# Vision tower layer on 8 cores: projection weights in one transfer, wider weight rows, orders laid anew

## The chip, the cores and the metric

One Trainium2 chip, all 8 of its cores, one launch. Each core computes 8 of 64 images and holds its own copy of every weight; the cores don't exchange anything. The metric is the time of the whole execution on the device in microseconds (us), that of the slowest core.

The engines of a core, by their names in the profile: PE is TensorE's matmul, PEld its weight load, DVE is VectorE, ACT is ScalarE, POOL is GpSimd, SP is SyncE, which here issues all transfers.

## The reference

Three stages follow each other on 64 images of 3 x 96 x 96, all in float32:

```python
# tokens: 36 patches of 768 pixels per image
z = _layernorm(patches, ln1_g, ln1_b)
z = jnp.einsum('bnp,pe->bne', z, W_proj) + b_proj
z = _layernorm(z, ln2_g, ln2_b)
z = jnp.concatenate([cls, z], axis=1) + pos_emb      # 37 tokens of 256
# layer one: attention with 16 heads, post-norm
h = _layernorm(z + attention(z, Wq, Wk, Wv, Wo), axis=-1)
# layer two: attention without output projection, plus experts
gate = jax.nn.softmax(x @ W_gate + b_gate, axis=-1)
top_g, top_i = jax.lax.top_k(gate, TOP_K)            # 2 of 8
moe = sum of combine[e] * (x @ W_experts[e] + b_experts[e])
out = _layernorm(h + attention(h, W_qkv) + moe, axis=-1)
```

## The kernel before

A core's 8 images are 296 tokens of 37 per image. They lie in three tiles of 2, 3 and 3 images (74, 111 and 111 rows). The pixels of a tile are `xt[t]`, one row of 3 KB for each token.

**The head.** The first norm is folded into the projection. PE turns a tile's pixels by six transposes (`turn_pixels(t)`), ACT evicts three of the results with the norm's gain (`turned_pixels(t)`) and DVE the other three (`pixels_rest(t)`). PE multiplies them by the projection weights `wp` in two halves of three matmuls: `embed_first(t)` and `embed_rest(t)`. Tile 0 carries two rows more, from which the correction row `gc` is made (`projected_rows` on ACT); `gc` also holds the bias row `bp`. Mean and deviation of the pixels come from DVE (`pixel_stats`, `pixel_mean`) and POOL (`deviation`, a square root); `turn_stats(t)` on PE turns them, and `shift(t)` adds the correction. DVE and POOL then normalize the result to `h` (`projected_stats`, `projected_mean`, `centred`, `inverse_root(1, t)`, `tokens`), and PE turns it by `turn_tokens(t)`. Before the data is there PE runs idle matmuls (`keep_warm`).

**The loads.** SP issues them one after the other in the order of the code. `wp` comes in two halves (`WP_PARTS = 2`), each with 128 rows of 3 KB, one ahead of the pixels of tile 1 and one behind them. `embed_first(0)` waits for the first half, `embed_rest(0)` for the second. `wa` holds the weights for queries, keys, values and the output of layer one in one tile of 8 KB per partition; the first three come in 256 rows of 3 KB, those of the output in 256 rows of 1 KB. `wb`, the weights of layer two, come in 128 rows of 6 KB, and the experts `we` in 128 rows of 16 KB.

**Attention.** For each of 4 pairs of images in each layer (units u = 0 to 7): `scores(u)` on PE, `less_max(u)` on DVE, `exps(u)` on ACT, `turn_probs(u)` on PE, `turned_probs(u)` on ACT, `outputs(u)` on PE, `divide(u)` on DVE, which writes `osb`. `turn_values(u)` on PE and `block_values(u)` on DVE lay out the values. Projections are `keys_in`, `queries_in` and `values_in`, with batches 0 and 1 for layer one and 2 and 3 for layer two. In layer two SP sends `osb` on to `arow` by transfers (`put_rows(p)`).

**Experts.** `choose(t)` on DVE and `weigh(t)` on POOL make the weights `comb`. `experts(t, pair)` on PE computes two experts of a tile; half of the results is added by DVE (`add_experts`), half is scaled by ACT (`scale_experts`) and added up by POOL (`add_scaled`). DVE joins the sums (`add_offsets`, `add_side`, `add_attended`), `finish(t)` takes the statistics of the last norm, POOL the root (`inverse_root(3, t)`), and DVE writes the result (`last_normed(t)`), which SP stores. ACT rounds the experts' weights (`round_experts`) and POOL forms what rounding left (`experts_rest`, `tokens_rest`).

**What sets the order.** Each engine has one list of calls, written out by hand one below the other at the end of its block, and works through it strictly in that order. Between engines there are semaphores. PSUM has eight banks of fixed use; `take(b, ...)` lets PE wait until the reader of a bank's last content is done.

Of the kernel before, what the change touches and what calls it, by code (L numbers as in the profile page):

```python
# [18 lines left out]
P = 128  # L19
# [5 lines left out]
D = 256  # L25
# [17 lines left out]
WP_PARTS = 2  # L43
# [32 lines left out]
def vit_layer(nc, a):  # L76
    with ExitStack() as ctx:
# [18 lines left out]
        wa = sb("wa", [P, DC, 4 * D])  # L96
# [143 lines left out]
        def _(sp):  # L240
# [10 lines left out]
            sp.dma_start(gc[EXT + 2:XR, :], a["bp"]).then_inc(in_bp, 16)  # L251
            projection(0)
            pixels(1)
            projection(1)
            pixels(2)
            sp.dma_start(rows[:, :, :], a["rows"]).then_inc(in_rows, 16)
            sp.dma_start(wa[:, :, 0:3 * D], a["wa"][:, :, 0:3 * D]).then_inc(in_wa, 16)
            sp.dma_start(late[:, :], a["late"]).then_inc(in_late, 16)
            sp.dma_start(wa[:, :, 3 * D:], a["wa"][:, :, 3 * D:]).then_inc(in_wo, 16)
# [28 lines left out]
        def _(pool):  # L288
# [98 lines left out]
            ones_in()  # L387
# [5 lines left out]
            inverse_root(1, 1)  # L393
            inverse_root(1, 2)
            experts_rest(0)
            experts_rest(1)
            residual_bias(0)
            residual_bias(1)
            residual_bias(2)
# [3 lines left out]
            experts_rest(3)  # L403
# [3 lines left out]
            tokens_rest(1)  # L407
            add_scaled(0, 0)
            tokens_rest(2)
            weigh(1)  # L410
            weigh(2)
            add_scaled(0, 2)
            inverse_root(3, 0)
            add_scaled(1, 0)
# [7 lines left out]
        def _(act):  # L422
# [153 lines left out]
            round_tokens(0)  # L576
            exps(3)
            keys(2)
            turned_outputs(2)
            queries(2)  # L580
# [5 lines left out]
            scale_experts(0, 0)  # L586
            turned_weights(0)
            turned_normed(2)
            round_tokens(1)
            gate_exps(1)  # L590
            exps(4)
            values(3)
            round_tokens(2)
# [3 lines left out]
            gate_exps(2)  # L597
            exps(5)
            turned_probs(5)
            turned_weights(1)  # L600
            scale_experts(0, 2)
            exps(6)
            turned_probs(6)
            exps(7)
            scale_experts(1, 0)
            scale_experts(1, 2)
            turned_probs(7)
            turned_weights(2)
# [4 lines left out]
        def _(pe):  # L613
# [37 lines left out]
            def embed_rest(t):  # L651

                m = XWIDE[t]
                if t == 0:
                    pe.wait_ge(in_wp[1], 16)
# [6 lines left out]
            def turn_stats(t):  # L662

                m = ROWS[t]
                take(KX, row_sb, t + 1)
                pe.wait_ge(neg_made, t + 1)
                pe.wait_ge(std_made, t + 1)
                pe.transpose(bank(KX)[0:XR, 0:m], pack[0:m, t, :], ident[0:m, 0:m]).then_inc(row_ps, 1)
# [112 lines left out]
            def project(t):  # L781
# [5 lines left out]
                for i in range(DC):  # L787
                    last = pe.matmul(bank(KX)[0:m, 0:D], aT[:, i, ROW0[t]:ROW0[t] + m], wa[:, i, 3 * D:4 * D], start=(i == 0), stop=(i == DC - 1))  # L788
# [58 lines left out]
            keep_warm(1)  # L847
            keep_warm(2)
# [17 lines left out]
            keys_in(0)  # L866
            queries_in(0)
            turn_tokens(1)
# [16 lines left out]
            outputs(1)  # L885
            turn_probs(2)
            turn_values(3)
# [21 lines left out]
            offsets(0)  # L909
            values_in(3)  # L910
            turn_probs(4)
# [13 lines left out]
            experts(0, 3)  # L925
            scores(7)
# [9 lines left out]
            turn_weights(2)  # L936
# [9 lines left out]
        def _(dve):  # L946
# [224 lines left out]
            pixel_stats(0)  # L1171
            projection_rows()
            pixel_mean(0)
            pixels_rest(0)
            pixel_stats(1)
# [160 lines left out]
```

## Time and profile before

| | |
|---|---|
| median of 3 runs | 94.63 us (94.51 to 94.70) |
| the profiled execution | 94.49 us, span of its slowest core (core 2) 92.9 us |
| spans of the 8 cores | 91.3 to 92.9 us |
| busy in that span | PE 79.1 us (85%), DVE 59.9, ACT 37.8, POOL 37.7 |
| loaded | 6.22 MB per core |

The span goes from the first to the last instruction of a core; the execution's own time has some 1.6 us more around it. Times in a trace count from the start of that core's span. A busy time counts only work, not waiting; an engine that is not busy costs nothing unless another one waits for it. So the chain of waits is read beside the busy times.

### The profile page before, as it was taken

Reading aid. Unit: us, or ns where it says so; the run is one execution under the profiler, and the core shown is the slowest. Engines: PE = TensorE matmul, PEld = TensorE weight load, DVE = VectorE, ACT = ScalarE, POOL = GpSimd, SP = SyncE. Lnnn points to the kernel's source line nnn. Section 1 sums busy time; section 2 is a strip of 40 time slices with the busy share of each in tenths; the row PEclk is TensorE's granted clock in tenths of the full one; section 3 lists DMA queues with packets and bytes.
Section 4 is the critical chain, followed back from the end, with each engine's and each line's share of the span. In section 5 each row is a group of like instructions: output and inputs, shape, how many; then the busy total and the mean of one; then the engine's idle time right before and its main releaser. Section 6 shows DMA issues by size and latency. Waiting matters only on the chain.

```text
span 92.9 us, 2415 instructions; the slowest of 8 cores (91.3 to 92.9 us)
## 1 busy us (share of the span) xinstructions
PE 79.1 (85%) x706; PEld 61.9 (67%) x706; DVE 59.9 (64%) x163; ACT 37.8 (41%) x97; POOL 37.7 (41%) x82
## 2 busy tenths in 40 slices
PE   3992899899899987999999899999979999998000
PEld 2881687567899866869776579985747777676000
DVE  4352439367666569795677855599898684766740
ACT  3311225012679976855531567534352615051000
POOL 2082043435273799419306441620470048047030
PEclk9999999999999999999999999999999999999985
DMA  1489999998400000000000000000001012002001
GB/s 16 136 182 255 237 230 332 425 395 300 180 4 0 4 7 0 0 0 7 0 0 7 4 0 0 0 0 7 0 0 30 20 31 56 6 14 71 0 0 49
DMA packets 2718, 6.98 MB, mean 75 GB/s; under 512 B 417, under 2 KB 1522, under 8 KB 2578
## 3 DMA queue, kind: packets, MB, share of 16 engines
q1 hardware_dynamic: 2706, 6.84, 25.4%
q8 instruction: 6, 0.10, 0.5%
q14 instruction: 6, 0.05, 0.2%
HBM read 6.22 MB, written 0.31 MB: 70 GB/s over the span
## 4 chain that ended last, share of the span: by engine, by line
PE 45%; DVE 18%; issue 13%; POOL 9%; DMA 7%; ACT 1%; DVEq 1%; SPq 1%; POOLq 1%; ACTq 0%
PE ps L716 12%; DMA wp<-in_wp 7%; POOL side L385 5%; PE ps L649 5%; PE ps L763 4%; PE ps L777 4%; PE ps L658 4%; PE ps L737 3%; POOL rstd L325 2%; PE ps L686 2%; PE ps L751 2%; DVE vbd L1035 2%; PE ps L788 2%; DVE kz L1024 2%; PE ps L679 2%
## 5 line engine op out<-in xcount | busy, mean ns | idle before, releaser
L352 POOL TENSOR_TENSOR we_lo<-we,we_hi 128x512 fp32r<-128x512 f32 x8 | 10.0, 1277 | 4.5 <-ACT we_hi L494 4.5
L322 POOL TENSOR_SCALAR var_eps<-mv 111x1 f32<-111x1 f32 (+1 forms) x6 | 1.1, 191 | 17.5 <-DVE mv L1157 12.8
L716 PE MATMUL ps<-tT,wb 128*128 128x74 f32 (+1 forms) x48 | 8.0, 316 | 0.2
L716 PE MATMUL ps<-hT,wa 128*128 128x74 f32 (+1 forms) x48 | 7.8, 315 | 0.1
L716 PEld LDWEIGHTS ps<-hT,wa 128*128 128x128 f32 x48 | 7.3, 191 | 0.7 <-issue 0.7
L716 PEld LDWEIGHTS ps<-tT,wb 128*128 128x128 f32 x48 | 7.2, 191 | 0.7 <-issue 0.7
L520 ACT ACTIVATE scaled<-ps,comb 111x256 f32<-111x256 f32 (+1 forms) x12 | 5.0, 465 | 6.2 <-PE ps L824 6.2
L824 PE MATMUL ps<-we_hi,tT_hi 128*111 128x512 f32 (+1 forms) x22 | 7.5, 421 | 0.0
L463 ACT ACTIVATE prob<-prob 101x592 f32<-101x592 f32 x8 | 5.5, 693 | 4.0 <-DVE prob L1047 4.0
L824 PE MATMUL ps<-we_hi,tT_lo 128*111 128x512 f32 (+1 forms) x22 | 6.9, 394 | 0.0
L824 PE MATMUL ps<-we_lo,tT_hi 128*111 128x512 f32 (+1 forms) x22 | 6.9, 393 | 0.0
L1045 DVE TENSOR_REDUCE mx<-ps 101x16 f32<-101x592 f32 x8 | 6.2, 772 | 1.0 <-PE ps L751 1.0
L1035 DVE TENSOR_TENSOR vbd<-ps,cst 111x512 f32<-111x512 f32 x8 | 5.5, 683 | 2.1 <-PE ps L737 2.1
L1047 DVE TENSOR_TENSOR prob<-ps,mx 101x592 f32<-101x592 f32 x8 | 6.2, 776 | 0.8
L952 DVE BATCH_NORM_STATS2 stat<-xt 111x6 f32<-111x384 f32 (+1 forms) x6 | 3.1, 550 | 5.7 <-DMA xt<-in_xt 5.7
L530 ACT ACTIVATE xT<-ps,cst 128x111 f32<-128x111 f32 (+1 forms) x9 | 2.4, 342 | 10.0 <-PE ps L632 10.0
L763 PE MATMUL ps<-perm,prob 101*111 101x101 f32 x48 | 6.3, 267 | 0.0
L649 PE MATMUL ps<-wp,xT 128*111 128x256 f32 (+1 forms) x18 | 4.6, 390 | 2.0 <-DMA wp<-in_wp 1.8
L777 PEld LDWEIGHTS ps<-vbd,pT 111*37 111x37 f32 (+1 forms) x192 | 4.8, 114 | 2.2 <-issue 1.8
L469 ACT ACTIVATE pT<-ps 111x444 f32<-111x444 f32 x8 | 4.3, 542 | 4.5 <-PE ps L763 4.4
L751 PE MATMUL ps<-kz,qT 64*64 64x148 f32 (+1 forms) x128 | 5.8, 295 | 0.4 <-DVE kz L1024 0.3
L777 PE MATMUL ps<-vbd,pT 111*37 111x51 f32 (+1 forms) x192 | 5.6, 207 | 0.5 <-DVE osb L1058 0.5
(119 smaller groups left out, 169.9 us busy)
## 6 DMA issues: line engine op xcount, KB each, us to landing
we<-in_we SPq DMA_DIRECT2D x1, 2048.0 KB, 15.8
wp<-in_wp SPq DMA_DIRECT2D x2, 384.0 KB, 7.6
wa<-in_wa SPq DMA_DIRECT2D x1, 768.0 KB, 11.8
wb<-in_wb SPq DMA_DIRECT2D x1, 768.0 KB, 17.3
xt<-in_xt SPq DMA_DIRECT2D x2, 336.0 KB, 8.7
rows<-in_rows SPq DMA_DIRECT2D x1, 336.0 KB, 10.8
wa<-in_wa SPq DMA_DIRECT2D x1, 256.0 KB, 11.1
arow<-osb SPq DMA_DIRECT2D x8, 32.0 KB
```

What stands on the lines that cost most here:

```text
L352: pool.tensor_tensor(we_lo[:, i, cut], we[:, i, cut], we_hi[:, i, cut].bitcast(F32), ALU.subtract).then_inc(welo_made, 1)
L463: act.activation(p8, p8, ACT.Exp, scale=float(HD) ** -0.5).then_inc(exp_made, 1)
L520: act.activation(scaled[0:m, q, k, :], bank(EXPERT[pair % 2])[0:m, k * D:(k + 1) * D], ACT.Copy, scale=comb[0:m, t, e:e + 1]).then_inc(sca ...
L649: pe.matmul(bank(EMBED[t])[0:m, 0:D], xT[t][:, f, 0:m], wp[:, f, :], start=(f == 0), stop=False)
L716: last = pe.matmul(bank(to)[:, c * (n1 - n0):(c + 1) * (n1 - n0)], w[:, i, j * D + c * P:j * D + (c + 1) * P], src[:, i, n0:n1], start=(i ...
L751: last = pe.matmul(bank(SCORES + r)[AT * i:AT * i + m, c * KW:(c + 1) * KW], qT[GROUP * r:GROUP * (r + 1), c, n0:n0 + m], kz[GROUP * r:GRO ...
L763: last = pe.transpose(bank(PT)[0:FULL, b * PW:b * PW + LIVE], prob[:, u % 2, h0 * S:h0 * S + FULL], perm[:, :])
L777: last = pe.matmul(bank(O)[AT * i:AT * i + m, h0 * VW:(h0 + w) * VW], pT[0:w * S, u % 2, n0:n0 + m], vbd[0:w * S, 2 * p + i, h0 * VW:(h0 + ...
L824: last = pe.matmul(bank(b)[0:m, :], x[:, i, n0:n0 + m], w[:, i, 2 * pair * D:2 * (pair + 1) * D], start=(k == 0), stop=(k == len(terms) - 1))
L1035: dve.tensor_tensor(vbd[:, 2 * p:2 * p + 2, :].rearrange("p i (h v) -> p i h v", v=VW)[:, :, :, 0:HD], bank((QX, KX)[p % 2])[0:FULL, 0:2 * ...
L1045: dve.tensor_reduce(m16, score_banks(), AX.X, ALU.max).then_inc(max_made, 1)
L1047: dve.tensor_tensor(prob[:, u % 2, 0:PROBS].rearrange("p (g j k) -> p g j k", g=RG, k=S), score_banks(), m16.unsqueeze(3).to_broadcast([LI ...
```

## The change

`wp` comes in one transfer with 128 rows of 6 KB, ahead of the pixels of tiles 1 and 2. `bp` is issued behind the pixels of tile 2. `wa` holds only queries, keys and values and comes in 128 rows of 6 KB; the output weights have a tile `wo` of their own, with 128 rows of 2 KB. The lists of POOL, ACT, PE and DVE are laid in another order; no work is added or removed, and `turn_stats(0)` gets a wait for `cst`, as it now stands before the transposes that had it.

```diff
-WP_PARTS = 2
+WP_PARTS = 1
-        wa = sb("wa", [P, DC, 4 * D])
+        wa = sb("wa", [P, DC, 3 * D])
+        wo = sb("wo", [P, DC, D])
...
             pixels(0)
             sp.dma_start(cst[:, :], a["cst"]).then_inc(in_cst, 16)
-            sp.dma_start(gc[EXT + 2:XR, :], a["bp"]).then_inc(in_bp, 16)
             projection(0)
             pixels(1)
-            projection(1)
             pixels(2)
+            sp.dma_start(gc[EXT + 2:XR, :], a["bp"]).then_inc(in_bp, 16)
...
-            sp.dma_start(wa[:, :, 0:3 * D], a["wa"][:, :, 0:3 * D]).then_inc(in_wa, 16)
+            sp.dma_start(wa[:, :, :], a["wa"]).then_inc(in_wa, 16)
...
-            sp.dma_start(wa[:, :, 3 * D:], a["wa"][:, :, 3 * D:]).then_inc(in_wo, 16)
+            sp.dma_start(wo[:, :, :], a["wo"]).then_inc(in_wo, 16)
@@ POOL
-            ones_in()
             deviation(0)
...
             inverse_root(1, 1)
+            residual_bias(0)
+            residual_bias(1)
             inverse_root(1, 2)
+            ones_in()
+            residual_bias(2)
             experts_rest(0)
             experts_rest(1)
-            residual_bias(0)
-            residual_bias(1)
-            residual_bias(2)
...
-            experts_rest(3)
...
             tokens_rest(1)
+            experts_rest(3)
             add_scaled(0, 0)
+            weigh(1)
             tokens_rest(2)
-            weigh(1)
+            add_scaled(0, 2)
             weigh(2)
-            add_scaled(0, 2)
+            add_scaled(1, 0)
             inverse_root(3, 0)
-            add_scaled(1, 0)
@@ ACT
             turned_stats(0)
+            projected_rows()
+            turned_stats(1)
             turned_pixels(2)
-            turned_stats(1)
-            projected_rows()
...
+            round_experts(2)
             exps(1)
-            round_experts(2)
             turned_outputs(0)
             turned_probs(1)
+            round_experts(3)
             exps(2)
-            round_experts(3)
...
+            round_tokens(1)
             turned_weights(0)
+            exps(4)
             turned_normed(2)
@@ PE
             keep_warm(1)
+            turn_stats(0)
             keep_warm(2)
             turn_pixels(0)
             keep_warm(3)
             embed_first(0)
             turn_pixels(1)
-            turn_stats(0)
+            embed_rest(0)
+            turn_pixels(2)
             embed_first(1)
-            embed_rest(0)
             turn_stats(1)
-            turn_pixels(2)
             embed_rest(1)
...
+            turn_values(3)
             turn_probs(2)
-            turn_values(3)
...
+            turn_probs(4)
             values_in(3)
-            turn_probs(4)
...
             turn_values(6)
+            turn_values(7)
             experts(0, 2)
-            turn_weights(1)
             scores(6)
-            turn_values(7)
...
             experts(1, 0)
+            experts(1, 1)
+            outputs(6)
             offsets(1)
-            outputs(6)
-            experts(1, 1)
+            turn_weights(2)
             experts(1, 2)
@@ DVE
             pixel_stats(0)
+            pixel_mean(0)
             projection_rows()
-            pixel_mean(0)
...
+            block_values(1)
             divide(0)
-            block_values(1)
...
             less_max(5)
+            divide(4)
             block_values(6)
+            less_max(6)
             choose(2)
-            less_max(6)
+            add_experts(0, 3)
             block_values(7)
-            divide(4)
-            add_experts(0, 3)
+            add_side(0)
             divide(5)
+            add_attended(0)
+            finish(0)
             less_max(7)
-            add_side(0)
             divide(6)
-            add_attended(0)
             add_offsets(1)
-            finish(0)
...
             add_side(1)
+            divide(7)
             add_experts(1, 3)
-            divide(7)
             finish(1)
             add_offsets(2)
-            last_normed(1)
             add_experts(2, 2)
             add_side(2)
             add_attended(2)
+            last_normed(1)
             add_experts(2, 3)
```

## Rows read from the trace of the kernel before

**Rows 1.** The page, chain that ended last by line, as shares of the span.

```profile
PE ps L716 12%; DMA wp<-in_wp 7%; POOL side L385 5%; PE ps L649 5%; PE ps L763 4%; PE ps L777 4%; PE ps L658 4%; PE ps L737 3%; POOL rstd L325 2%; PE ps L686 2%; PE ps L751 2%; DVE vbd L1035 2%; PE ps L788 2%; DVE kz L1024 2%; PE ps L679 2%
```

**Rows 2.** Spans of the cores.

```profile
core 0: 91.8 us, clock 0.983
```

**Rows 3.** Timeline of core 0: start us, us, engine, line, operation.

```profile
8.18 1.51 PE L649 MATMUL ps<-wp,xT 128*98 128x256 f32 x6
```

**Rows 4.** Chain in order of time, core 2: start us, us, what.

```profile
1.94 0.33 SPq L251
2.31 6.45 DMA wp<-in_wp
...
9.00 1.51 PE ps L649 x6
10.51 0.47 PE ps L632 x3
11.06 0.36 ACT xT L530
...
11.56 1.52 PE ps L649 x6
...
16.40 0.34 issue
...
20.77 0.32 PE ps L686 x2
```

**Rows 5.** Stretches, core 2: PE, PEld, DVE, ACT, POOL busy; PEclk, DMA share, GB/s.

```profile
4.30:8.80 4.50, 2.92 (x17) 2.24 (x15) 2.19 (x9) 0.75 (x3) 2.69 (x14) 1.00 0.91 202
...
10.40:12.00 1.60, 1.36 (x10) 1.13 (x10) 1.34 (x4) 0.91 (x4) 0.07 (x1) 1.00 1.05 229
...
13.50:15.00 1.50, 1.50 (x13) 1.28 (x12) 1.50 (x5) 0.14 (x1) 0.00 (x0) 1.00 0.99 329
...
17.20:20.00 2.80, 2.80 (x14) 2.08 (x13) 1.65 (x5) 0.26 (x1) 1.10 (x4) 1.00 1.02 408
...
61.00:70.00 9.00, 8.34 (x127) 6.02 (x126) 7.97 (x22) 3.20 (x9) 2.81 (x7) 1.00 0.01 2
```

**Rows 6.** Timeline of the head, core 2: what each waited for stands in brackets.

```profile
3.18 0.43 SPq L246 DMA_DIRECT2D wp<-in_wp  x1
...
4.51 1.17 POOL L300 COPY vbd<-cst 111x16 f32<-111x16 f32 x8 [3.13 <-DMA cst<-in_cst]
...
6.60 0.70 POOL L335 TENSOR_TENSOR pack<-var_eps,half 74x2 f32<-74x2 f32 x1 [0.21 <-POOL var_eps L331]
...
7.80 0.60 SPq L260 DMA_DIRECT2D we<-in_we  x1
8.45 0.43 SPq L261 DMA_DIRECT2D wb<-in_wb  x1
...
10.45 1.02 DVE L952 BATCH_NORM_STATS2 stat<-xt 111x6 f32<-111x384 f32 x2 [2.90 <-DMA xt<-in_xt]
```

**Rows 7.** The tile wp, core 2: from issue to landing of its two transfers.

```profile
DMA to landing us min/median/max: 6.5/7.6/8.7
```

**Rows 8.** Issues of transfers, core 2: KB, us from issue to landing.

```profile
we<-in_we SPq DMA_DIRECT2D x1, 2048.0 KB, 15.8
...
wa<-in_wa SPq DMA_DIRECT2D x1, 768.0 KB, 11.8
wb<-in_wb SPq DMA_DIRECT2D x1, 768.0 KB, 17.3
```

**Rows 9.** Timeline, core 2, PE behind the head.

```profile
35.39 0.36 PE L686 MATMUL ps<-perm,osb 101*128 101x101 f32 x2 [0.50 <-DVE osb L1058]
...
69.08 0.71 PE L777 MATMUL ps<-vbd,pT 111*37 111x51 f32 x24 [0.54 <-DVE osb L1058]
```

**Rows 10.** Timeline, core 2, the close on DVE.

```profile
79.20 0.42 DVE L1129 TENSOR_TENSOR acc<-side,acc 111x256 f32<-111x256 f32 x1 [1.57 <-POOL side L385]
...
85.90 0.42 DVE L1129 TENSOR_TENSOR acc<-side,acc 111x256 f32<-111x256 f32 x1 [0.65 <-POOL side L385]
...
90.21 0.41 DVE L1162 TENSOR_SCALAR y<-y,mv,rstd 111x256 f32<-111x256 f32 x1 [1.16 <-POOL rstd L325]
```

More of the change, by code:

```diff
@@ L575, in _ @@
             turned_normed(0)
-            round_tokens(0)
             exps(3)
@@ L579, in _ @@
             turned_outputs(2)
+            round_tokens(0)
             queries(2)
@@ L586, in _ @@
             scale_experts(0, 0)
+            round_tokens(1)
             turned_weights(0)
+            exps(4)
             turned_normed(2)
-            round_tokens(1)
             gate_exps(1)
-            exps(4)
+            round_tokens(2)
             values(3)
-            round_tokens(2)
             keys(3)
@@ L596, in _ @@
             queries(3)
-            gate_exps(2)
             exps(5)
             turned_probs(5)
-            turned_weights(1)
+            gate_exps(2)
             scale_experts(0, 2)
@@ L603, in _ @@
             turned_probs(6)
+            turned_weights(1)
+            scale_experts(1, 0)
+            turned_weights(2)
             exps(7)
-            scale_experts(1, 0)
             scale_experts(1, 2)
             turned_probs(7)
-            turned_weights(2)
             scale_experts(2, 0)
@@ L654, in embed_rest @@
                 if t == 0:
-                    pe.wait_ge(in_wp[1], 16)
+                    pe.wait_ge(in_wp[WP_PARTS - 1], 16)
                 for f in range(FH, FC):
@@ L665, in turn_stats @@
                 take(KX, row_sb, t + 1)
+                if t == 0:
+                    pe.wait_ge(in_cst, 16)
                 pe.wait_ge(neg_made, t + 1)
@@ L787, in project @@
                 for i in range(DC):
-                    last = pe.matmul(bank(KX)[0:m, 0:D], aT[:, i, ROW0[t]:ROW0[t] + m], wa[:, i, 3 * D:4 * D], start=(i == 0), stop=(i == DC - 1))
+                    last = pe.matmul(bank(KX)[0:m, 0:D], aT[:, i, ROW0[t]:ROW0[t] + m], wo[:, i, :], start=(i == 0), stop=(i == DC - 1))
                 last.then_inc(wo_ps, 1)
@@ L866, in _ @@
             keys_in(0)
+            turn_tokens(1)
             queries_in(0)
-            turn_tokens(1)
             values_in(0)
@@ L919, in _ @@
             turn_values(6)
+            turn_values(7)
             experts(0, 2)
-            turn_weights(1)
             scores(6)
-            turn_values(7)
             turn_probs(5)
             experts(0, 3)
+            turn_weights(1)
             scores(7)
@@ L935, in _ @@
             experts(1, 3)
-            turn_weights(2)
             outputs(7)
@@ L1171, in _ @@
             pixel_stats(0)
+            pixel_mean(0)
             projection_rows()
-            pixel_mean(0)
             pixels_rest(0)
             pixel_stats(1)
+            pixels_rest(1)
             pixel_mean(1)
+            pixels_rest(2)
             pixel_stats(2)
-            pixels_rest(1)
-            pixels_rest(2)
             pixel_mean(2)
@@ L1182, in _ @@
             projected_mean(0)
+            projected_stats(1)
             centred(0)
-            projected_stats(1)
+            projected_mean(1)
             tokens(0)
-            projected_mean(1)
             centred(1)
+            tokens(1)
             projected_stats(2)
             projected_mean(2)
-            tokens(1)
             centred(2)
@@ L1207, in _ @@
             divide(2)
+            spread_keys(2)
             logits(0)
-            spread_keys(2)
             divide(3)
@@ L1219, in _ @@
             add_experts(0, 1)
+            choose(1)
             block_values(4)
-            choose(1)
             spread_keys(3)
@@ L1318 @@
         "wp": np.ascontiguousarray(by_chunk(as_np(L0_tok_W_proj))),
-        "wa": np.ascontiguousarray(by_chunk(qk_by_group(np.concatenate([as_np(w).T for w in (L0_attn_Wq, L0_attn_Wk, L0_attn_Wv, L0_attn_Wo)], 1)))),
+        "wa": np.ascontiguousarray(by_chunk(qk_by_group(np.concatenate([as_np(w).T for w in (L0_attn_Wq, L0_attn_Wk, L0_attn_Wv)], 1)))),
+        "wo": np.ascontiguousarray(by_chunk(as_np(L0_attn_Wo).T)),
         "wb": np.ascontiguousarray(by_chunk(qk_by_group(as_np(L0_ffn_W_qkv)))),
```

## The prediction, made before the change was run

> **What bounds the kernel now.** I read the page first. In its chain by line the reader is to see that TensorE (PE) leads, and that one transfer, the first half of wp, is a step of its own [rows 1]. Next come the cores: core 0 begins its first embedding matmuls at 8.18 us and ends at 91.8, core 2, the slowest, at 9.00 and 92.9 [rows 2 to 4]. From that start to the end it is 83.6 and 83.9 us, so the cores differ by when wp lets PE begin. What is won or lost before that point, or in the embedding behind it, moves the end one for one as long as PE goes on without a stop.
>
> Then the chain in order of time [rows 4]. From 9.00 to 20.67 it is nearly all PE: six half-embeddings (about 1.4 us each), transposes of pixels, and the shifts. Two holes stand in it: 10.98 to 11.56, where PE waits for ScalarE (ACT) to evict the turned pixels of tile 1, and 16.40 to 16.75, where the shift waits for gc. Together they are 0.58 + 0.35 = 0.93 us, so the work itself is 11.67 - 0.93 = 10.74 us. Behind that the stretches show how full each engine is: from 61 to 70 us PE is busy for 8.34 us of 9.00, and VectorE (DVE) for 7.97 [rows 5]; there a gain needs both. The profiled execution took 94.49 us, 1.6 us more than its span, and the median of the runs shown is 94.63; I sum against 94.49 and add 0.14 at the end.
>
> **The change, part by part.**
>
> *wp in one transfer.* Before, the first half (384 KB) is issued at 2.31 us and lands at 8.76 [rows 4]. The transfers land in the order in which they are issued: the pixels of tile 1 let DVE go at 10.45, and the second half lands at 3.18 + 8.7 = 11.88 [rows 6, 7]. Now both halves stand ahead of tile 1, and PE begins at W, when all 768 KB are there. What does the second half cost when it follows at once? Upper end: the pace of this stretch, 11.88 - 10.40 = 1.5 us for 384 KB, so W = 10.25. Nearest row for 128 rows of 6 KB: wb, of just that shape and size, lands at 8.45 + 17.3 = 25.75, behind we at 7.80 + 15.8 = 23.60 [rows 6, 8], so 2.15 us for 768 KB. The first half now takes from 4.5 us, when cst is there [rows 6], to 8.76, which is 4.3 us against the second's 1.5: 2.8 us of slow start, at 202 GB/s [rows 5]. If that stays and the whole goes at wb's pace, W = 4.5 + 2.8 + 2.15 = 9.45. The issue of the bias row (0.33 us, [rows 4]) no longer stands ahead of wp; whether that shortens the slow start no row shows, so it is worth 0 to 0.33. Lower end: PE can't begin before the turned pixels of tile 0 are evicted, about 7.9 us (below). I take W = 9.25, between 9.45 and 9.12, because wb has the same descriptors; ends 7.9 and 10.25.
>
> *What hides the later start.* PE's new order is embed_first(0), turn_pixels(1), embed_rest(0), turn_pixels(2), embed_first(1): a half-embedding lies between each transpose and its use and covers the eviction, and gc is made after embed_rest(0), some 3 us before shift(0). So both holes close if the pixels come in time. Tile 1 is wanted at W + 1.6 and comes 10.45 - 8.76 = 1.7 us after wp at the pace of before: 0.1 at most. PE then reaches turn_tokens(0) at W + 0.24 + 10.74 + 0.1, where 0.24 is its lag behind the landing. Before it was there at 20.77 [rows 4], so the break-even is W = 9.7. With 9.25: **-0.45 us**; with the ends, -1.8 to +0.55.
>
> *The statistics of tile 0 ahead of the warm-up.* turn_stats(0) now stands before the third idle matmul and before turn_pixels(0), and waits for the square root on GpSimd (POOL; start 6.60, 0.70 us, [rows 6]). ones_in no longer precedes it there, so it comes some 0.45 us sooner, done at 6.85. Queued behind the wait on PE are the idle matmul and the transposes of tile 0, which end at about 7.6; the eviction gives xT from 7.9. wp lands later, so this is free; without that cover it would cost what xT comes later than wp.
>
> *bp, rows, wa, wo.* bp goes behind the pixels; shift(0) wants it at W + 7, about 16 us, some 3 us after the pixels of tile 2. wa, now in 128 rows of 6 KB, is first used behind turn_tokens(0) at 20.77, and lands before, as it is issued ahead of we (7.80) and took 11.8 us [rows 6, 8]: a gain there is hidden. wo is used later still. I count 0.
>
> *The order behind the head.* (a) divide(0) goes behind block_values(1), which fits between two steps of DVE; PE's wait of 0.50 us for its osb [rows 9] grows by about 0.1. exps(2) goes behind round_experts(3) and arrives 0.8 later, but turn_values(3) is put ahead of turn_probs(2), so PE has work. Sum +0.1; ends 0 and +0.4. (b) turn_probs(4) goes ahead of values_in(3), whose input comes just as PE is free: -0.05. (c) divide(4) goes ahead of block_values(6). Its lateness cost PE 0.54 us ahead of outputs(5) [rows 9]. DVE has no room, so what it overtakes comes 0.7 later, but block_values(6) still comes before experts(0,3) wants it, and turn_values(7), put ahead of experts(0,2), takes some of PE's time: -0.45 at experts(1,0); ends -0.54 and +0.3. (d) POOL takes residual_bias early and experts_rest(3) late, both beside other work: 0.
>
> *The close.* divide(7) now stands between add_side(1) and add_experts(1,3), whose reading frees the bank for experts(2,1); reciprocal and product are 0.70 us more on that path. Against it, add_side(1) waited 1.57 us for POOL [rows 10], which will have add_scaled(1,0) and the root of tile 0 done sooner: -0.35. last_normed(1) moves from ahead of add_experts(2,2), where the wait of 0.65 us for POOL's last side sum [rows 10] hid it, to between add_attended(2) and add_experts(2,3). There each DVE step is on the chain: 0.41 us as for the last tile [rows 10], less a lag of some 0.1 between dependent steps that it fills, +0.3. Sum +0.65; ends 0, if PE ends later than the side sum, and +1.2.
>
> Sum: -0.45 + 0.1 - 0.05 - 0.45 + 0.65 = **-0.2 us**: 94.29 on the profiled execution, 94.43 on the median; I say **94.4**.
>
> **The rivals.**
>
> *Bytes alone set wp's price.* Rows of 6 KB then buy nothing, the second half costs 1.5 us, W = 10.25, and the head loses 0.55 instead of winning 0.45: 95.4, slower. It decides from W = 9.7 on. For it: wa, in 3 KB rows, already brings the rate to 329 GB/s. Against it: at about the same busy share of the DMA engines (1.05 and 1.02) the rate was 229 GB/s with the 3 KB rows of wp and the pixels and 408 with 16 KB rows [rows 5]. The Trainium skill (DMA: Bandwidth & Descriptors, Specifications) puts line rate at transfers of 512 B and up. By that rule rows of 3 KB and 6 KB cost the same per byte, which is this rival; the rows just named agree with it for wa and disagree for the pixels.
>
> *A large gain.* If the slow start came from the queue ahead of wp, or DVE's late steps fall into waits for PE, W is 8.7, the head wins 1.0 and the close costs 0.2: 93.5. Against it: on core 2 the second half would have to follow in no time.
>
> *Nothing comes through.* The close takes its +1.2, or the head stays at its break-even: 94.6 to 95.
>
> *The clock falls.* PE idles between the warm-up and wp, and longer than before. It had 2.92 us of work from 4.30 to 8.80 and the granted clock stayed at 1.00, that is 2.4 GHz [rows 5]; the same work will be spread over more time. At 1.2 GHz the first two half-embeddings would take 2.8 us more: some 97.
>
> **How the numbers follow.** A measurement of this kernel can tell 0.2%, 0.19 us, from no change. Forecast 0.40, from 94.1 to 94.7, of which half is faster, 0.18 within and 0.02 slower; bytes 0.20, slower; large gain 0.26, faster; nothing 0.10, 0.06 within and 0.04 slower; clock 0.04, slower. Faster 0.46, within 0.24, slower 0.30. The range leaves out the clock and the far ends of the bytes and of the large gain: 93.4 to 95.4. As both signs have much of the chance, the likeliest case's own range is 94.1 to 94.7.
>
> **What would show it.** Right: on the slowest core the first matmuls of embed_first(0) start at 9.2 to 9.5; no wait for ACT or gc from there to turn_tokens(0), which comes at 20.2 to 20.5; no wait ahead of outputs(5); last_normed(1) in DVE's row between add_attended(2) and the last expert sums. Wrong: wp landing beyond 9.7, PE waiting for the pixels of tile 1, or a granted clock under 1.00 before 86 us.

## The result, and the profile after the change

The changed kernel takes **96.66 us** (median of four runs, 96.35 to 98.02), the kernel before 94.62: a ratio of **1.020, 95% interval 1.017 to 1.023**. The change made it slower by 2%. The profiled execution took 96.62 us. In most of the later executions, of the kernel before too, some cores had a lower mean granted clock (about 0.94) and ended later, so the experiments below are compared by landings and by the time from PE's first embedding to the end on cores that kept their clock, rather than by medians. The spans of the changed kernel's cores, first; they answer to [rows 2]:

```profile
core 0: 92.7 us, clock 0.975
core 1: 91.6 us, clock 0.988
core 2: 95.0 us, clock 0.975
core 3: 94.8 us, clock 0.960
core 4: 92.8 us, clock 0.991
core 5: 92.5 us, clock 0.993
core 6: 92.6 us, clock 0.976
core 7: 95.1 us, clock 0.958
```

Before, the cores ended between 91.3 and 92.9 us. Now five still do (91.6 to 92.8) and three, 2, 3 and 7, end at about 95. Two things have to be explained: why the five are no earlier than before, and what the three lost. The transfer of wp comes first, issued at 1.94 us on every core. Its rows in the DMA issues (KB, us from issue to landing) of core 1, the earliest, and core 7, the latest:

```profile
wp<-in_wp SPq DMA_DIRECT2D x1, 768.0 KB, 7.2
...
wp<-in_wp SPq DMA_DIRECT2D x1, 768.0 KB, 9.0
```

So wp is there at 9.1 to 11.0 us, 10.3 on a mean of the eight cores; I had 9.25 as the value and 10.25 as the upper end. The timeline answers to [rows 3, 4, 9 and 10]: PE and then DVE on core 1, which kept its clock, then PE on cores 2 and 7 (start us, us, engine, line, operation, and in brackets the idle time before and what ended it):

```profile
9.39 1.51 PE L649 MATMUL ps<-wp,xT 128*98 128x256 f32 x6 [0.45 <-DMA wp<-in_wp]
...
20.24 0.32 PE L688 MATMUL ps<-cst,h 74*128 74x74 f32 x2 [0.33 <-DVE h L1016]
...
34.89 0.36 PE L688 MATMUL ps<-perm,osb 101*128 101x101 f32 x2 [0.50 <-DVE osb L1060]
...
67.91 0.70 PE L779 MATMUL ps<-vbd,pT 111*37 111x51 f32 x24
...
69.15 0.70 PE L826 MATMUL ps<-we_hi,tT_hi 128*111 128x512 f32 x2
...
77.78 0.43 DVE L1131 TENSOR_TENSOR acc<-side,acc 111x256 f32<-111x256 f32 x1 [0.70 <-POOL side L385]
...
84.70 0.43 DVE L1131 TENSOR_TENSOR acc<-side,acc 111x256 f32<-111x256 f32 x1 [0.34 <-POOL side L385]
85.30 0.43 DVE L1126 TENSOR_TENSOR acc<-arow,acc 111x256 f32<-111x256 f32 x1 [0.17 <-DVE acc L1131]
85.64 0.41 DVE L1164 TENSOR_SCALAR y<-y,mv,rstd 111x256 f32<-111x256 f32 x1
85.97 0.48 DVE L1150 SCALAR_TENSOR_TENSOR acc<-ps,comb,acc 111x256 f32<-111x256 f32 x1
...
89.02 0.41 DVE L1164 TENSOR_SCALAR y<-y,mv,rstd 111x256 f32<-111x256 f32 x1 [1.16 <-POOL rstd L325]
...
11.07 2.20 PE L649 MATMUL ps<-wp,xT 128*98 128x256 f32 x6 [2.39 <-DMA wp<-in_wp]
...
23.59 0.32 PE L688 MATMUL ps<-cst,h 74*128 74x74 f32 x2 [0.32 <-DVE h L1016]
...
11.23 2.17 PE L649 MATMUL ps<-wp,xT 128*98 128x256 f32 x6 [2.13 <-DMA wp<-in_wp]
```

From PE's first embedding to the end it is 91.6 - 9.39 = 82.2 us on core 1 (82.2 to 82.3 on all five cores that kept the clock), where it was 83.6 to 84.1 before: behind the start the kernel gained some 1.6 us. The start went the other way: over the eight cores it was at 7.43 to 9.06 us and is at 9.39 to 11.23, which on the five takes the gain back. On the slowest cores, 2 and 7, the same six matmuls also took 2.20 and 2.17 us in place of 1.51. The stretches of core 2 say why, then those of core 7 (columns as in [rows 5]):

```profile
4.90:8.30 3.40, 2.41 (x17) 1.83 (x15) 0.99 (x5) 0.20 (x1) 1.07 (x3) 1.00 0.79 216
8.30:11.70 3.40, 1.01 (x5) 0.56 (x4) 0.70 (x3) 0.55 (x3) 0.00 (x0) 1.00 1.06 227
11.70:15.20 3.50, 3.50 (x14) 2.69 (x13) 1.73 (x5) 1.07 (x4) 0.00 (x0) 0.51 1.03 281
15.20:20.00 4.80, 4.80 (x27) 3.67 (x26) 2.48 (x10) 1.49 (x5) 2.66 (x6) 1.00 1.05 394
...
8.00:9.50 1.50, 1.10 (x10) 0.63 (x8) 0.70 (x3) 0.75 (x3) 0.00 (x0) 1.00 1.05 238
9.50:10.00 0.50, 0.00 (x0) 0.00 (x0) 0.00 (x0) 0.00 (x0) 0.00 (x0) 1.00 0.93 203
```

On core 2 PE stood idle from 8.68 us until its first embedding at 11.07. Some 0.6 us after that the granted clock fell; the stretch from 11.70 to 15.20 has 0.51, about 1.2 in place of 2.4 GHz, and the next one 1.00 again. From the first embedding to turn_tokens(0) core 2 took 23.59 - 11.07 = 12.52 us and core 1 took 20.24 - 9.39 = 10.85: the fall cost 1.67 us (on core 3, too, the stretch takes 12.53). The sum for the slowest core, 7 now and 2 before, is +2.2 (start, 11.23 for 9.00) + 1.7 (clock) - 1.7 (the rest, 82.2 for 83.9) = +2.2, which is what the spans say: 95.1 - 92.9.

### The profile page after: what moved, and what is told of

It reads as the page before. It is cut to its first block, busy times and chain, and to the rows that moved or that the text cites. A ratio compares the mean times of both kernels' runs of the same rounds, so it can differ in the third digit from the quotient of the medians.

```text
span 95.1 us, 2415 instructions; the slowest of 8 cores (91.6 to 95.1 us)
## 1 busy us (share of the span) xinstructions
PE 81.0 (85%) x706; PEld 62.9 (66%) x706; DVE 61.1 (64%) x163; ACT 37.4 (39%) x97; POOL 38.8 (41%) x82
## 4 chain that ended last, share of the span: by engine, by line
PE 56%; DVE 14%; DMA 10%; issue 9%; POOL 5%; POOLq 1%; SPq 1%; DVEq 1%; ACT 1%; ACTq 0%
PE ps L718 13%; PE ps L826 11%; DMA wp<-in_wp 10%; PE ps L779 5%; PE ps L765 5%; PE ps L739 4%; PE ps L649 4%; PE ps L753 4%; PE ps L658 3%; POOL rstd L325 2%; PE ps L688 2%; PE ps L790 2%; PE ps L632 2%; DVE acc L1150 2%; POOL side L385 2%
## 5 line engine op out<-in xcount | busy, mean ns | idle before, releaser
L385 POOL TENSOR_TENSOR side<-scaled,side 111x256 f32<-111x256 f32 (+1 forms) x6 | 4.6, 766 | 10.8 <-ACT scaled L520 10.3
L1026 DVE TENSOR_SCALAR kz<-kT,cst 128x148 f32<-128x148 f32 (+1 forms) x16 | 5.5, 405 | 3.3 <-ACT kT L443 3.3
L649 PE MATMUL ps<-wp,xT 128*111 128x256 f32 (+1 forms) x18 | 5.2, 430 | 2.1 <-DMA wp<-in_wp 2.1
L1150 DVE SCALAR_TENSOR_TENSOR acc<-ps,comb,acc 111x256 f32<-111x256 f32 (+1 forms) x10 | 4.8, 481 | 3.0 <-PE ps L826 2.0
L530 ACT ACTIVATE xT<-ps,cst 128x111 f32<-128x111 f32 (+1 forms) x9 | 2.4, 342 | 10.3 <-PE ps L632 10.3
L331 POOL TENSOR_SCALAR var_eps<-mv 111x1 f32<-111x1 f32 (+1 forms) x3 | 0.6, 189 | 14.3 <-DVE mv L959 14.3
L322 POOL TENSOR_SCALAR var_eps<-mv 111x1 f32<-111x1 f32 (+1 forms) x6 | 1.1, 190 | 12.8 <-DVE mv L1159 6.8
L765 PEld LDWEIGHTS ps<-perm,prob 101*111 101x111 f32 x48 | 5.3, 176 | 1.3 <-issue 1.2
## 6 DMA issues: line engine op xcount, KB each, us to landing
wa<-in_wa SPq DMA_DIRECT2D x1, 768.0 KB, 12.8
xt<-in_xt SPq DMA_DIRECT2D x2, 336.0 KB, 10.3
```

The costliest lines, as they stand in the source:

```text
L385: pool.tensor_tensor(side[0:m, t, :], scaled[0:m, q, k, :], other, ALU.add).then_inc(side_made, 1)
L649: pe.matmul(bank(EMBED[t])[0:m, 0:D], xT[t][:, f, 0:m], wp[:, f, :], start=(f == 0), stop=False)
L765: last = pe.transpose(bank(PT)[0:FULL, b * PW:b * PW + LIVE], prob[:, u % 2, h0 * S:h0 * S + FULL], perm[:, :])
L1026: dve.tensor_scalar(kz[:, :, i0:i1, j * S:(j + 1) * S], kT[:, :, n0:n1].rearrange("p c (i k) -> p c i k", k=S), cst[:, C_KM + j:C_KM + j + ...
L1150: dve.scalar_tensor_tensor(out=mid if k == 0 else dst, in0=out, scalar=comb[0:m, t, e:e + 1], in1=src if k == 0 else mid, op0=ALU.mult, op ...
```

## The experiments

**Is the fall of the clock made by the change, and by what?** More idle matmuls ahead of the embedding fill PE's idle stretch:

```diff
             keep_warm(3)
+            for k in range(4, 7):
+                keep_warm(k)
             embed_first(0)
```

> The changed kernel with three more idle matmuls of PE between the fourth one and embed_first(0). Theory A (the clock): on three cores of the changed kernel PE stood idle for over 2 us ahead of wp and its granted clock then fell to 1.2 GHz from 11.7 to 15.2 us; those cores take 83.9 us from PE's first embedding matmul to the end, the others 82.2. With PE busy, no core falls: slowest span 11.1 + 82.2 = 93.3, time 94.9. Rival (the fall has another cause, or costs nothing, and only the late landing of wp counts): clock under 1.00 on two or three cores again, 96.4 to 96.7.

The profiled execution took 95.7 us, and no core's clock fell early, though wp landed even later (10.6 us on a mean of the cores, 11.5 on the last). Core 0, the one that began last:

```profile
8.30:11.70 3.40, 1.79 (x9) 1.23 (x7) 0.70 (x3) 0.67 (x3) 0.00 (x0) 1.00 1.05 219
11.70:15.20 3.50, 3.41 (x20) 2.78 (x21) 2.10 (x7) 1.07 (x4) 0.13 (x1) 1.00 1.01 257
```

Its clock stays at 1.00 in the stretch in which core 2 of the changed kernel had 0.51, with its first embedding at 11.79, and it ends at 94.2: 82.4 us from there, nearly as on the undisturbed cores of the changed kernel. (94.9 us had been expected; the rest is the later landing.) The other way round, turn_stats(0) goes back behind turn_pixels(1), so the warm-up is not interrupted, ends earlier and leaves a longer idle stretch:

```diff
             keep_warm(1)
-            turn_stats(0)
...
             turn_pixels(1)
+            turn_stats(0)
             embed_rest(0)
```

> The changed kernel with turn_stats(0) back behind turn_pixels(1), so that PE's warm-up and the transposes of tile 0 don't wait for POOL and end at 7.2 to 8.0 us. wp lands as in the changed kernel, 9.1 to 11.0. Theory A (the idle stretch of PE up to wp's landing lets the clock fall): it is now longer, so the granted clock falls to half between 10 and 15 us on at least three cores, those with the latest wp. Rival S (it was PE's wait for POOL in the middle of the warm-up): no core's clock falls ahead of 80 us, and the time is 95.0 to 95.8.

It took 96.98 us, and the clock fell on cores 1, 4 and 6. The timeline of cores 4 and 7:

```profile
11.45 1.51 PE L649 MATMUL ps<-wp,xT 128*98 128x256 f32 x6 [3.54 <-DMA wp<-in_wp]
...
11.38 1.51 PE L649 MATMUL ps<-wp,xT 128*98 128x256 f32 x6 [3.36 <-DMA wp<-in_wp]
```

The clock of core 4 fell to its lower level from 12.8 us; that of core 7, idle nearly as long, did not, and that of core 1 fell after only 2.14 us of idling. In the kernel with 3 KB rows (below) it fell on four cores, on one of them after 1.46 us. So without the added idle matmuls the clock fell early on ten of 24 cores in these three profiles (3, 3 and 4), with them on none of 16 (here and in the version of the close below). It is the idle stretch, not the wait for POOL, that exposes the clock, but its length alone doesn't decide. The Trainium skill (TensorE: Matmul & The Clock Gate, Part 1: The HAM clock gate) says that the clock is set by how busy PE has been lately, judged at moments that don't follow the kernel's start; that two cores with nearly the same idle stretch part here agrees with it.

**Loads or orders?** One kernel has the new orders with the loads of wp and of the bias row as before, the other the old orders with the new loads:

```diff
-WP_PARTS = 1
+WP_PARTS = 2
...
+            sp.dma_start(gc[EXT + 2:XR, :], a["bp"]).then_inc(in_bp, 16)
             projection(0)
             pixels(1)
+            projection(1)
             pixels(2)
-            sp.dma_start(gc[EXT + 2:XR, :], a["bp"]).then_inc(in_bp, 16)
```

> The changed kernel with the loads of wp and bp as before (two halves of 3 KB rows around the pixels of tile 1, bias row ahead): the orders alone. Theory B (the loss is all in the landing of wp, the new orders gain 1.5 us from PE's first embedding matmul to the end): PE starts at 9.0 on the slowest core, embed_rest(0) waits for the second half until 11.9, 0.9 us later than PE wants it; 9.0 + 82.2 + 0.9 = 92.1, time 93.7. Rival (the new orders only close holes that the late start left open, and are worth nothing with the old loads): 94.6.

> The kernel before with the loads of wp and bp of the change (one transfer of 6 KB rows ahead of tile 1, bias row behind): the loads alone. Theory B: PE starts at 11.1 on the slowest core and needs 83.9 from there: span 95.0, time 96.6 if the clock holds (the idle matmuls stand as before), 98.3 if it falls. Rival (the loads cost nothing by themselves, the order of PE is at fault): 94.6 to 95.

With the new orders and the old loads (96.72 us profiled, the clock of cores 0 and 5 fell) the cores that kept their clock took 83.4 to 83.7 us from the first embedding, hardly less than the 83.6 to 84.1 before, because embed_rest(0), now ahead of turn_pixels(2) and embed_first(1), waits for the second half of wp. Core 4:

```profile
10.23 0.77 PE L633 MATMUL ps<-cst,xt 111*128 111x111 f32 x6
11.91 1.51 PE L659 MATMUL ps<-wp,xT 128*98 128x256 f32 x6 [0.91 <-DVE xT L980]
```

The row names VectorE's xT, which was long done; the second half, issued at 3.19 us and 8.5 us on its way, landed at 11.69.

With the old orders and the new loads it was 99.4 us in the profiled execution (99.38 median): wp landed at 10.2 on a mean of the cores, on cores 0, 4 and 5 the first matmuls took 2.5 to 2.9 us at the lower clock, and the undisturbed cores (3: 8.20 to 91.9) took 83.7. The loads alone cost, and the new order of the embedding gives nothing back without them, as it wants all of wp at once. Of the first expectation the rival came nearer; the second's loss went beyond its theory's 98.3, as the clock of core 0 came back only at 17.3 us and that of core 2 fell in mid-kernel.

**Why does wp land so late?** Four kernels change only how it is cut and when what is behind it is issued. The first cuts the same single transfer into 256 rows of 3 KB (the input is laid out to match), the second makes two transfers of it, both ahead of tile 1:

```diff
-sp.dma_start(wp[:, f0:f1, :], a["wp"][:, f0:f1, :]).then_inc(in_wp[k], 16)
+sp.dma_start(wp[:, f0:f1, :].rearrange("p (h f) d -> p h (f d)", h=2), a["wp"].rearrange("h p w -> p h w")).then_inc(in_wp[k], 16)
```

> The changed kernel with the same one transfer of wp, cut into rows of 3 KB (256 of them) in place of 6 KB (128). Rival R2 (6 KB rows are the slow thing): wp lands by 9.8 us on a mean of the cores, 0.4 us sooner than the changed kernel's 10.3, and the time is 96.2 or less. Theory P (rows of this size don't matter, the slowest engine does): 10.0 to 10.7 on a mean of the cores, 10.6 to 11.2 on the last, and a time of 96.2 to 97.2.

```diff
-WP_PARTS = 1
+WP_PARTS = 2
...
             projection(0)
+            projection(1)
             pixels(1)
```

> The changed kernel with wp in two halves of 3 KB rows again, but both still ahead of the pixels of tile 1. Theory P (place: what counts is that 768 KB more are asked for at the start, and that the slowest of the DMA engines ends them): the first half lands at 8.0 to 9.0 us as before the change, the second at 10.0 to 11.0, where the one transfer landed (10.1 on a mean of the cores). Rival R (the one transfer, or its 6 KB rows, is itself slow): the second half is there by 9.7 on a mean of the cores. By both, PE starts at 8.5 to 9.2 and, no longer idle so long, keeps its full clock to 80 us on at least seven cores; it then waits for the second half or for tile 1, so that the time is 94.6 to 96.

The third holds everything behind wp until wp is there, the fourth does the same with two transfers:

```diff
             projection(0)
+            sp.wait_ge(in_wp[0], 16)
             pixels(1)
```

> The changed kernel with the pixels of tile 1, and all transfers behind them on SP's queue, issued only when wp has landed: wp shares the DMA engines with nothing that is asked for behind it. Theory P (the slowest DMA engine sets the landing): wp still lands at 9.7 to 11.0 us, and in the last microsecond ahead of it the core moves less than half of the 240 GB/s that the changed kernel moved there, since most engines are done. Rival Q (shared bytes: tile 1's pixels take wp's place): wp lands at 8.5 to 9.5 on a mean of the cores, and the rate stays above 200 GB/s up to its landing. By both tile 1 comes 2 us later or more, so that the time is 96.5 to 99.

> e6_hold with wp in two halves of 3 KB rows, tile 1 and all behind it issued only when both have landed. In e5_two the second half landed at 9.6 us on a mean of the cores, in the changed kernel the one transfer at 10.3. Theory N (one transfer or two is the same; e5_two only issued tile 1 0.5 us later): the second half lands at 8.3 to 8.9 us on a mean of the cores, where e6_hold's one transfer landed (8.6). Rival R (one transfer of 768 KB is slower in itself): 7.6 to 8.1. By both PE then waits for tile 1, with 96.5 to 99 us in all.

Two versions meant to be fast (below) hold it for a shorter time. All of wp has landed, as a mean of the eight cores and from the first to the last of them:

| kernel | tile 1 issued at, us | wp landed, us | profiled execution, us |
|---|---|---|---|
| before (two halves, tile 1 between) | 2.7 | 11.2 (10.3 to 12.1) | 94.49 |
| after: one transfer, 6 KB rows | 2.4 | 10.3 (9.1 to 11.0) | 96.62 |
| one transfer, 3 KB rows | 2.4 | 10.4 (10.0 to 10.7) | 96.3 |
| two transfers, 3 KB rows | 2.9 | 9.6 (9.0 to 10.1) | 95.9 |
| held to DVE's mean | 5.9 to 6.5 | 8.8 (7.7 to 10.1) | 97.53 |
| held to POOL's root | 6.8 to 7.4 | 8.7 (7.6 to 9.1) | 94.27 |
| held to wp's landing, one transfer | 8.1 to 9.0 | 8.6 (8.0 to 8.9) | 97.88 |
| held to wp's landing, two transfers | 8.3 to 9.1 | 8.4 (8.2 to 9.0) | 99.84 |

(With a full hold tile 1 comes so late that PE idles a second time, 1.4 to 3.4 us, and on several cores the clock falls behind that; their times say nothing of wp.)

The row size does nothing (10.3 and 10.4). The Trainium skill (DMA: Bandwidth & Descriptors, Specifications) has line rate from 512 B on; that 3 KB and 6 KB rows land alike here agrees with it. One transfer or two is nearly the same as well, once nothing follows (8.6 and 8.4); the 0.7 us between them without a hold go with tile 1 being issued 0.5 us later, though that this is their cause is not shown by itself. What counts is when the transfers behind wp are issued. The stretches of core 7 with the full hold, to be read beside the last two of the changed kernel above:

```profile
6.00:7.00 1.00, 1.00 (x3) 0.33 (x1) 0.32 (x3) 0.00 (x0) 0.79 (x2) 1.00 0.78 276
7.00:7.50 0.50, 0.35 (x3) 0.33 (x2) 0.00 (x0) 0.00 (x0) 0.24 (x2) 1.00 0.62 258
7.50:8.00 0.50, 0.50 (x3) 0.47 (x3) 0.00 (x0) 0.00 (x0) 0.00 (x0) 1.00 0.21 86
8.00:9.50 1.50, 1.50 (x13) 1.06 (x11) 0.70 (x3) 0.75 (x3) 0.00 (x0) 1.00 0.00 0
```

The share of busy DMA engines drains from 0.78 to 0.21 as wp ends, and 768 KB are there at 8.6 us. In the changed kernel the engines stay full (1.05, 238 GB/s) and wp takes 2.4 us longer on this core. The trace also has the time of each of the 16 counts by which a transfer reports its landing. On core 7 of the changed kernel 15 of wp's had come by 8.36 us and the last came at 10.99; with the hold 15 had come by 8.45 and the last at 8.56. So most of wp is there as early in both, and the tail is late (on core 0 eight counts come behind 8.2 us, the last at 10.19, and with the hold at 8.54). That the engines that are done with wp go on to tile 1 and leave the last ones only a share of the pace fits this, but no row shows a single engine. Nor is it separated whether a core's own queue or that of the seven others, which hold at the same time, slows the tail. Both expectations were half right: the rate did fall to 86 GB/s ahead of the landing (theory P), and wp did land early (rival Q). The Trainium skill (DMA: Bandwidth & Descriptors, Why a DMA increments its semaphore by 16 and not by 1) says that a transfer runs on up to 16 engines that finish independently, and that only the last one's count means that all has landed; the counts of core 7 agree with it.

**What did the close cost?** The version with more idle matmuls, with last_normed(1) back ahead of add_experts(2,2):

```diff
             add_offsets(2)
+            last_normed(1)
             add_experts(2, 2)
             add_side(2)
             add_attended(2)
-            last_normed(1)
             add_experts(2, 3)
```

> As the run with three more idle matmuls, and last_normed(1) back ahead of add_experts(2,2). Theory C (the prediction's): it costs 0.3 us between add_attended(2) and add_experts(2,3), so this run is 0.3 us faster than the other. Rival: DVE waits there anyway, no difference (under 0.1).

DVE's close on core 0 of this version:

```profile
86.20 0.43 DVE L1133 TENSOR_TENSOR acc<-side,acc 111x256 f32<-111x256 f32 x1 [0.32 <-POOL side L385]
86.80 0.42 DVE L1128 TENSOR_TENSOR acc<-arow,acc 111x256 f32<-111x256 f32 x1 [0.17 <-DVE acc L1133]
87.47 0.48 DVE L1152 SCALAR_TENSOR_TENSOR acc<-ps,comb,acc 111x256 f32<-111x256 f32 x1 [0.24 <-DVE acc L1128]
...
90.52 0.41 DVE L1166 TENSOR_SCALAR y<-y,mv,rstd 111x256 f32<-111x256 f32 x1 [1.16 <-POOL rstd L325]
```

From the last side sum to the last y it is 90.52 - 86.20 = 4.32 us, and in the changed kernel, with last_normed(1) in between, 89.02 - 84.70 = 4.32. The step costs nothing: add_experts(2,3) begins 0.67 us behind add_attended(2) in both, as it waits for its result anyway, and last_normed(1) fits into that wait. (Core 0 of the version with more idle matmuls alone has the same 0.67 and 4.32.) The spans (82.2 to 82.4 us from the start against 82.3 to 82.8) had looked like 0.2; the rows say no.

**A version that beats both?** Five tries. The first two are the shorter holds; SP waits for POOL's root or DVE's mean of tile 0, and last_normed(1) stands as in the diff above:

```diff
             projection(0)
+            sp.wait_ge(std_made, 1)
             pixels(1)
```

> The changed kernel with two edits: SP issues the pixels of tile 1, and all behind them, only when POOL has the root of tile 0 (at about 7.1 us; in the changed kernel at about 2.3), and last_normed(1) stands ahead of add_experts(2,2) again. Theory N (what is queued behind wp takes the pace of the DMA engines that still have rows of wp): wp lands at 8.2 to 9.1 us on all cores, as with the full hold, and not at 9.1 to 11.0; tile 1 lands 3.2 us behind its issue, at 10.0 to 10.8, so PE waits for it 0 to 0.6 us; start at 8.7 to 9.2, then 82.2 to 82.9 us to the end: 92.6 to 93.6 us, faster than both kernels. Rival L (the loads pushed late take it back: wa, we and wb come 2 to 3 us later than before): PE waits for them behind 20 us, 83.5 us or more from the start, 94.2 or more in all.

> As e10_std, but SP waits for DVE's mean of tile 0 (5.6 to 6.2 us) in place of POOL's root: half the dose. Theory N: wp lands between the full hold's 8.0 to 8.9 us and the changed kernel's 9.1 to 11.0, at 8.5 to 9.5 on a mean of the cores; tile 1 at 9.0 to 9.8, so PE doesn't wait for it; start at 8.8 to 9.7, 82.2 to 82.5 us to the end: 92.8 to 93.8 us. Rival (the hold acts only as it empties the queue entirely): wp at 9.7 to 10.7 on a mean of the cores, 94.5 to 96.5 us.

With the root wp lands by 9.1 us on all cores and PE starts at 8.75 to 9.30, but on seven of the eight cores PE then waits 0.3 to 1.35 us for tile 1. Cores 2 and 0:

```profile
9.26 1.51 PE L650 MATMUL ps<-wp,xT 128*98 128x256 f32 x6 [0.64 <-DMA wp<-in_wp]
10.77 0.76 PE L633 MATMUL ps<-cst,xt 111*128 111x111 f32 x6
...
8.93 1.51 PE L650 MATMUL ps<-wp,xT 128*98 128x256 f32 x6
11.74 0.76 PE L633 MATMUL ps<-cst,xt 111*128 111x111 f32 x6 [1.31 <-DMA xt<-in_xt]
```

Core 2 ends at 91.8 (82.5 us), core 0 at 92.7 (83.8): the wait goes nearly one for one into the end. The profiled execution, in which no core was disturbed, took 94.27 us, beside 94.33 to 94.72 for such runs of the kernel before on that chip: about even. The median of all its six runs is 96.79, that of the kernel before on that chip 96.59, so no gain is shown. With the mean the landing is more scattered (7.7 to 10.1), and every run had a core that fell. The third try keeps the hold to the root and puts embed_rest(0) ahead of turn_pixels(1), to use wp while tile 1 is on its way:

```diff
             embed_first(0)
+            embed_rest(0)
             turn_pixels(1)
-            embed_rest(0)
-            turn_pixels(2)
             embed_first(1)
+            turn_pixels(2)
             turn_stats(1)
```

> As e10_std, with embed_rest(0) ahead of turn_pixels(1) and turn_pixels(2) behind embed_first(1): once wp is there, 2.9 us of PE's work need nothing of tile 1. Theory: wp at 7.6 to 9.1 us and PE's start at 8.7 to 9.3, as in e10_std; tile 1 (10.6 to 11.6) comes ahead of its use at about 12.0, so the wait for it, 0.3 to 1.3 us in e10_std, is gone on all cores; in exchange PE waits some 0.5 us for ScalarE's eviction of the turned pixels of tile 1. So 82.6 to 83.0 us from PE's start to the end on every undisturbed core, spans of 91.4 to 92.2, and 93.0 to 93.9 us where no core is disturbed. Rival: what was gained is lost to a new wait (for gc or the pixels of tile 2, now turned later): 83.4 us or more from the start, 94.3 or more.

The wait for tile 1 shrank (at most 1.0 us, none on three cores), but even those three took 83.1 to 83.2 us, between the theory's 83.0 and the rival's 83.4: the eviction of tile 1's pixels is uncovered again (0.31 us on every core), which explains a part of it. The profiled execution took 95.1 us, as the rival had it. The last two keep the two halves of wp and the embedding's order of before and take the rest of the change, with last_normed(1) as in the diff of the close; the second of them also has VectorE's order of before from projected_stats(0) to tokens(2):

```diff
-WP_PARTS = 1
+WP_PARTS = 2
...
             pixels(1)
+            projection(1)
...
             keep_warm(1)
-            turn_stats(0)
...
             turn_pixels(1)
-            embed_rest(0)
-            turn_pixels(2)
+            turn_stats(0)
             embed_first(1)
+            embed_rest(0)
             turn_stats(1)
+            turn_pixels(2)
             embed_rest(1)
```

> A version put together from what the runs showed: wp in two halves, the second behind the pixels of tile 1, and the order of the embedding, both as before the change; from the change the early eviction of gc on ScalarE, the bias row behind the pixels and the orders of the middle and the close, except that last_normed(1) stays ahead of add_experts(2,2). Theory: PE starts at 8.2 to 9.1 us, has no early fall of the clock, loses the hole of 0.35 us for gc, 0.5 of the middle and 0.2 to 0.3 of the close, so 82.4 to 82.7 us from PE's first embedding to the end (before 83.6 to 83.9): 93.2 to 93.8 us, ratio 0.985 to 0.992. Rival (the changed kernel's gain behind its start came from its late start, which let the pixels and the eviction of tile 1 be ready): 83.3 or more from the first embedding to the end, 94.2 to 94.7 us.

> e7_best with VectorE's order from projected_stats(0) to tokens(2) as before the change (centred(0) ahead of projected_stats(1), tokens(0) ahead of projected_mean(1), tokens(1) behind projected_mean(2)). In e7_best the hole for gc (0.4 us) was closed, but turn_tokens(0) waited 0.7 us for VectorE's h, which put it back. Theory: the wait for h falls to 0.3 or less and nothing takes its place, so 82.4 to 82.8 us from PE's first embedding to the end (e7_best 83.0 to 83.1, the kernel before 83.6 to 83.9), spans of 90.4 to 91.9 on undisturbed cores, 92.6 to 93.6 us where no core is disturbed, ratio 0.98 to 0.99. Rival (the head is bound by VectorE's work on tile 0 either way): the wait for h stays at 0.6 or more, 83.0 or more from the start, 93.3 to 94.3 us.

Core 3 of the first of them:

```profile
7.61 1.51 PE L650 MATMUL ps<-wp,xT 128*98 128x256 f32 x6
...
19.37 0.32 PE L689 MATMUL ps<-cst,h 74*128 74x74 f32 x2 [0.71 <-DVE h L1017]
```

From start to turn_tokens(0) it is 11.76 us, as on core 2 before (11.77): the hole for gc is closed, and a wait of 0.71 us for VectorE's h has come in its place. From there to the end at 90.6 it is 71.2 us, against 72.1 before: the gain behind the head holds with an early start. The time from the first embedding, 83.0 us, lies between the theory's 82.7 and the rival's 83.3. Over six runs the cores whose mean clock stayed at 0.972 or more (27 of 48) ended at 91.7 us on a mean, those of the kernel before on that chip (65 of 88) at 92.6. That points to 0.9 us, but no run of it had eight such cores, and more of its cores fell (21 of 48 against 23 of 88); whether its order has a hand in that is not shown. So that it beats the kernel before as a whole is **not settled**. VectorE's old order made it worse: turn_tokens(0) and its successor waited 0.8 us for h, and cores took 83.8 to 84.2 us; profiled 96.73, the one before it 96.27, both with cores that fell in mid-kernel.

## Why the prediction was wrong, point by point

- **wp in one transfer, W = 9.25: the step that failed.** I had the second half follow at wb's pace, 2.15 us for 768 KB, which is a rate with all engines full, and let a transfer land in the order of issue and for its own bytes. It landed at 10.3 on a mean and 11.0 on the last, beyond my upper end of 10.25. By bytes alone 9.25 was even too late: with nothing behind it wp is there at 8.6. The term that I left out is the delay of its last rows by the transfers issued behind it, 1.7 us on a mean. On the slowest core the start came 2.2 us later, where the break-even was a landing at 9.7. I also took wp to set the start on every core; on core 0 of the kernel before its first half was there at 7.2 us, and PE began at 8.18 without a wait for it.
- **The rival "bytes alone", W = 10.25,** was right that the rows of 6 KB buy nothing (10.3 and 10.4 us) and had about the right landing, but by the wrong reason: its price per byte is refuted by the hold, and its 95.4 us lacks the clock.
- **The rival of the clock, which had 0.04,** came in on three cores and set the end there. I priced it at 2.8 us and some 97; it cost 1.67 us, and 96.6 was measured. I gave it so little as I tied it to the warm-up being spread, with PE's start at 9.25; with the start at 11 the idle stretch is 2.4 us. The two misses are one chain: the late landing made the idle stretch.
- **The holes.** From first embedding to turn_tokens(0) core 1 took 10.85 us; I had 10.74 + 0.1 = 10.84. Both holes closed, and PE did not wait for tile 1. That the two numbers agree so well is partly luck: a wait of 0.33 us for h stands in the 10.85 that was not among my steps, and the work is some 0.2 us less than my 10.74.
- **turn_stats(0) ahead of the warm-up** was to be free behind 6.85. PE's row of it began at 6.74 to 7.48, up to 0.6 later, but wp came later still.
- **The middle.** From turn_tokens(0) to osb's turn it is 14.65 us (before 14.62): +0.03 for my +0.1. The wait ahead of outputs(5) is gone, as I said of divide(4) (no bracket at 67.91; 0.54 in [rows 9]). By experts(1,0), which the row at 69.15 begins, it is 48.91 us behind turn_tokens(0), before 49.56: -0.65 where I had +0.1 - 0.05 - 0.45 = -0.40. The row of core 2 before:

```profile
70.33 0.69 PE L824 MATMUL ps<-we_hi,tT_hi 128*111 128x512 f32 x2
```

- **The close, +0.65, cost nothing.** From experts(1,0) to the last side sum it is 84.70 - 69.15 = 15.55 us, before 85.90 - 70.33 = 15.57, and from there to the last y 4.32, before 4.31 [rows 10]. So the +0.7 for divide(7) does not show at the end, and last_normed(1), which I had at +0.3, is free. add_side(1) waited 0.70 us for POOL in place of 1.57, as I had said of POOL; how that and divide(7) make up for each other is not separated. Behind turn_tokens(0) the core gained 0.7 us, nearly all of it ahead of experts(1,0), where I had a loss of 0.25 in all.

## What to carry to other kernels

A transfer isn't finished when its bytes could be: a tile whose landing gates the start should have little queued behind it. Holding back what is wanted later has a price of its own (here PE then waited for tile 1, and no held version was shown to beat the kernel before), so price both sides. When a step waits longer ahead of TensorE, price the clock behind the wait as well: here it cost three of eight cores 1.7 us on top of the lateness. And one independent instruction between two dependent ones on an engine can be free; look at the gap between them before giving it its duration.

## What the runs showed of the hardware that was not expected

- A 768 KB load has landed 1.7 us sooner on a mean of the cores when nothing is queued behind it (8.6 against 10.3 us); on core 7, 15 of its 16 counts come by 8.36 or 8.45 us, and the last at 10.99 with the queue full or 8.56 with it empty.
- A hold has its price: tile 1 (336 KB), issued at 7.35 us on core 0 of the version held to POOL's root, ended PE's wait only at 11.74, 4.4 us later.
- Two cores with nearly the same idle stretch of TensorE (3.54 and 3.36 us) parted: the granted clock of one fell to 0.51, that of the other stayed at 1.00.
- An independent step of 0.41 us between two dependent steps of VectorE added 0.00 us to 4.32.
